# Layer 1's output product: from two f32 products per tile to six products of rounded halves

**Profiler page.** How to read it: one execution, slowest core, us unless ns; L and a number is a source line. 1 busy time by engine, 2 the same in 40 slices (tenths; PEclk the granted TensorE clock), 3 DMA queues, 4 the chain that set the end, 5 groups by cost and what they waited for, 6 DMA issues and landing times. The chain is left out here.

```text
span 884.8 us, 16848 instructions
## 1 busy us (share of the span) xinstructions
PE 848.7 (96%) x6067; PEld 759.5 (86%) x6067; DVE 688.4 (78%) x1306; ACT 524.4 (59%) x946; POOL 173.4 (20%) x187
## 2 busy tenths in 40 slices
PE   4989999899999999999999999999989999999998
PEld 3778999789999989898989999998887887879877
DVE  6788777565788887878787878785779989899864
ACT  4644454466556464656566564746487688576780
POOL 1000000230020211111111202003506155262202
PEclk9999999999999999999999999999999999999999
DMA  8302000184466657574838484742202022031101
GB/s 286 132 1 94 4 1 2 39 275 156 138 195 223 217 200 240 178 258 153 284 125 285 126 283 141 269 163 59 72 1 72 26 73 72 3 111 30 48 1 49
DMA packets 77396, 112.42 MB, mean 127 GB/s; under 512 B 7552, under 2 KB 64192, under 8 KB 77344
## 3 DMA queue, kind: packets, MB, share of 16 engines
q1 hardware_dynamic: 70864, 94.03, 31.5%
q0 software_dynamic: 6480, 17.70, 6.8%
HBM read 94.02 MB, written 17.69 MB: 126 GB/s over the span
## 5 line engine op out<-in xcount | busy, mean ns | idle before, releaser
L1337 ACT ACTIVATE h<-ps,b1T 128x512 f32<-128x512 f32 (+1 forms) x160 | 90.4, 588 | 125.5 <-PE ps L1201 125.2
L1199 PE MATMUL ps<-w2h,hh 128*128 128x256 f32 x568 | 162.8, 287 | 0.0
L1201 PE MATMUL ps<-w2h,hl 128*128 128x256 f32 x568 | 160.7, 283 | 0.0
L1200 PE MATMUL ps<-w2l,hh 128*128 128x256 f32 x568 | 160.6, 283 | 0.0
L1442 DVE TENSOR_TENSOR hl<-h,hh 128x512 fp32r<-128x512 f32 x124 | 85.5, 690 | 71.0 <-ACT hh L1341 62.7
L117 POOL DMA_INDIRECT rows<-xn_rows,row_tokens x49 | 49.4, 1007 | 461.4 <-PE ps L1207 309.7
L1199 PE MATMUL ps<-xTh,w1h 128*128 128x512 f32 (+1 forms) x320 | 110.6, 346 | 2.4 <-DVE xTl L1384 2.4
L1199 PEld LDWEIGHTS ps<-w2h,hh 128*128 128x128 f32 x568 | 108.6, 191 | 2.4 <-DVE hl L1442 0.2
L1200 PEld LDWEIGHTS ps<-w2l,hh 128*128 128x128 f32 x568 | 108.7, 191 | 2.0
L1200 PE MATMUL ps<-xTl,w1h 128*128 128x512 f32 (+1 forms) x320 | 110.4, 345 | 0.0
L1201 PE MATMUL ps<-xTh,w1l 128*128 128x512 f32 (+1 forms) x320 | 109.8, 343 | 0.0
(11 more groups left out here) (327 smaller groups left out, 2143.1 us busy)
## 6 DMA issues: line engine op xcount, KB each, us to landing
raw<-in_L_ffn_W SPq DMA_DIRECT2D x30, 1024.0 KB, 5.1
raw_odd<-in_L_ffn_W SPq DMA_DIRECT2D x28, 1024.0 KB
expert_out<-y SPq DMA_DIRECT2D x11, 512.0 KB
shared<-in_L_ffn_b SPq DMA_DIRECT2D x9, 512.0 KB
b2row<-in_L_ffn_b SPq DMA_DIRECT2D x29, 128.0 KB, 8.7
x_acc<-in_L_attn_x SPq DMA_DIRECT2D x3, 1024.0 KB, 9.0
xn_rows<-raw SPq DMA_DIRECT2D x3, 1024.0 KB, 4.4
out<-x_acc SPq DMA_DIRECT2D x3, 1024.0 KB
```

The costliest lines, as they stand in the source:

```text
L1199: pe.matmul(out, ah, bh, start=start, stop=False, skip_group_check=True)
L1200: pe.matmul(out, ah, bl, start=False, stop=False, skip_group_check=True)
L1201: return pe.matmul(out, al, bh, start=False, stop=stop, skip_group_check=True)
L1337: op = act.activation(h32[:, at, cols], ps[:, slot, cols], ACT.Relu, bias=s.b1T[:, ds(e * HC + w * tile.chunks + n, 1)])
```

**Starting point.**

| | before |
|---|---|
| median of three executions | 887.64 us |
| the profiled execution, its time | 886.6 us |
| its span | 884.8 us |
| TensorE (PE) busy | 848.7 us, 96% |
| VectorE (DVE) busy | 688.4 us, 78% |
| ScalarE (ACT) busy | 524.4 us, 59% |
| mean granted TensorE clock | 0.998 |

**Computes.**

```
xn  = layernorm(x)
qkv = xn @ W_qkv                       # 16 heads of 16; rope on q and k
q_feat, k_feat = elu(q * SCALE) + 1, elu(k) + 1
kv    = einsum('bhtd,bhtv->bhdv', k_feat, v)
denom = maximum(einsum('bhtd,bhd->bht', q_feat, k_feat.sum(2)), 1e-6)
att   = einsum('bhtd,bhdv->bhtv', q_feat, kv) / denom
attention = att @ W_out                # the product that is changed
mix = sigmoid(xr @ W_r.T) * (square(relu(xk @ W_k.T)) @ W_v.T)   # xr, xk: xn mixed with the token before
out = x + attention + mix
```

**Modification.** W_out is loaded later, into the last tiles of `att`, and is split in the first sequence into a rounded half `wouth` (ScalarE) and a low half `woutl` (VectorE). ScalarE's copy of the turned attention now writes the rounded half `oTh`; VectorE subtracts that from PSUM and writes the low half into `xh`, the buffer of the tokens' rounded halves. The output product makes six products per tile. In VectorE's program the measuring of the next sequence's second half stands behind the last two divisions instead of ahead of them, and its scales behind the subtractions. `den` lies in a shared buffer.

```diff
--- before.py
+++ after.py
@@ -1477,7 +1477,7 @@
     HD = rope_cos.shape[1]
     HP = P // HD
     NG = BT // 2
-    LOADS = 1 + 2 * DC + 2
+    LOADS = 2 * DC + 2
     HB = T // 2
     ps = s.ps
     with ExitStack() as ctx:
@@ -1506,7 +1506,7 @@
         xkT, xrT = s.mixed
         feat = sb("feat", [P, BT, 2 * D])
         act_k, gate = sb("act_k", [P, DC, T]), sb("gate", [P, BT, D])
-        oT, att = sb("oT", [P, DC, T]), sb("att", [P, BT, D])
+        oTh, att = sb("oTh", [P, DC, T], F32R), sb("att", [P, BT, D])
         prob = qk[:, :, :, :].rearrange("p u j e -> p u (j e)")
         ah, al, wh, wl = (s.folded[:, n] for n in range(4))
         row_sum, row_inv, neg_max = sb("row_sum1", [P, BT]), sb("row_inv1", [P, BT]), sb("neg_max1", [P, BT])
@@ -1518,7 +1518,8 @@
         kv = sb("kv", [P, DC, P + HP])
         same_head, head_of = sb("same_head", [P, P]), sb("head_of", [P, HP])
         picked = sb("picked", [P, BT, K], U32)
-        wout = sb("wout", [P, DC, D])
+        wout = att[:, BT - DC:, :]
+        wouth, woutl = sb("wouth", [P, DC, D], F32R), sb("woutl", [P, DC, D], F32R)
 
         wqkvh, wqkvl = sb("wqkvh", [P, DC, 3 * D], F32R), sb("wqkvl", [P, DC, 3 * D], F32R)
         xh = sb("xh1", [P, DC, T], F32R)
@@ -1526,7 +1527,7 @@
         wT = sb("wT", [P, 3, DC, D])
         mu, rest_of_mu = sb("mu", [P, 2, DC]), sb("rest_of_mu", [P, 2, DC])
         cos, sin = sb("cos", [P, BT, HD]), sb("sin", [P, BT, HD])
-        den = sb("den", [P, 2, 2, DC, HP])
+        den = s.shared[:, 0, 0:4 * DC * HP].rearrange("p (u j c h) -> p u j c h", u=2, j=2, c=DC)
 
         loaded, const_ready, weights_turned, weights_ready, passed = (sem(n) for n in (
             "loaded", "const_ready1", "weights_turned", "weights_ready", "passed1"))
@@ -1540,6 +1541,7 @@
         k_mm, k_out, squared, r_mm, gate_ready = (sem(n) for n in ("k_mm", "k_out", "squared", "r_mm", "gate_ready"))
         qT_mm, qT_ready, kv_mm, kv_ready, v_mm, gated = (sem(n) for n in (
             "qT_mm", "qT_ready", "kv_mm", "kv_ready", "v_mm", "gated"))
+        wout_loaded, wout_hi, wout_lo, oT_lo = (sem(n) for n in ("wout_loaded", "wout_hi", "wout_lo", "oT_lo"))
         nd_mm, den_step, att_ready, att_turned, oT_ready = (sem(n) for n in (
             "nd_mm", "den_step", "att_ready", "att_turned", "oT_ready"))
         wh_ready, wl_ready, xh_ready, xl_ready = (sem(n) for n in ("wh_ready1", "wl_ready1", "xh_ready1", "xl_ready1"))
@@ -1606,13 +1608,14 @@
 
         @block.sync
         def _(sp):
-            sp.dma_start(wout[:, :, :], W_out.rearrange("(c p) e -> p c e", p=P)).then_inc(loaded, 16)
             for n, m in enumerate((mu_r, mu_k)):
                 for c in range(DC):
                     sp.dma_start(mu[:, n, c:c + 1], m[c * P:(c + 1) * P].rearrange("(p a) -> p a", a=1)
                                  ).then_inc(loaded, 16)
             sp.dma_start(cos[:, :, :], rope_cos.rearrange("(i p) f -> p i f", p=P)).then_inc(loaded, 16)
             sp.dma_start(sin[:, :, :], rope_sin.rearrange("(i p) f -> p i f", p=P)).then_inc(loaded, 16)
+            sp.wait_ge(attended, ATTENDED + NS + 2)
+            sp.dma_start(wout, W_out.rearrange("(c p) e -> p c e", p=P)).then_inc(wout_loaded, 16)
             rows_out = out.rearrange("b (i p) d -> b p i d", p=P)
             for b in range(B - 1):
                 sp.wait_ge(final, NG * b + NG)
@@ -1898,7 +1901,7 @@
 
                     pe.wait_ge(att_ready, NG * b + 2 * (h + 1))
                     if h:
-                        pe.wait_ge(oT_ready, 4 * b + 2)
+                        pe.wait_ge(oT_lo, 4 * b + 2)
                     for c in range(DC):
                         for i in range(4):
                             mm = pe.transpose(ps[:, 2 + c, tile_of(i)], att[:, 4 * h + i, tile_of(c)], s.ident[:, :])
@@ -1906,11 +1909,14 @@
 
                 def project_out(h):
 
-                    pe.wait_ge(oT_ready, 4 * b + 2 * (h + 1))
+                    pe.wait_ge(wout_lo, 1)
+                    pe.wait_ge(oT_lo, 4 * b + 2 * (h + 1))
                     for n in (2 * h, 2 * h + 1):
                         for j in range(2):
-                            mm = product(ps[:, 4 + n, j * D:(j + 1) * D], lambda c: oT[:, c, tile_of(2 * n + j)],
-                                         lambda c: wout[:, c, :])
+                            at = tile_of(2 * n + j)
+                            mm = product_of_parts(ps[:, 4 + n, j * D:(j + 1) * D], lambda c: oTh[:, c, at],
+                                                  lambda c: xh[:, c, at], lambda c: wouth[:, c, :],
+                                                  lambda c: woutl[:, c, :])
                         mm.then_inc(out_mm, 1)
 
                 pe.wait_ge(squared, 4 * b + 4)
@@ -2053,6 +2059,9 @@
                     at = act_k[:, m, h * HB:(h + 1) * HB]
                     act.activation(at, at, ACT.Square).then_inc(squared, 1)
 
+                if first:
+                    act.wait_ge(wout_loaded, 16)
+                    act.activation(wouth[:, :, :], wout[:, :, :], ACT.Copy).then_inc(wout_hi, 1)
                 relu(0)
                 features(NG - 1)
                 for n in range(1, 4):
@@ -2077,7 +2086,7 @@
                     if m == 2 and not last:
                         deviation(b + 1, 1)
                     act.wait_ge(att_turned, 4 * b + m + 1)
-                    act.activation(oT[:, c, h * HB:(h + 1) * HB], ps[:, 2 + c, :], ACT.Copy).then_inc(oT_ready, 1)
+                    act.activation(oTh[:, c, h * HB:(h + 1) * HB], ps[:, 2 + c, :], ACT.Copy).then_inc(oT_ready, 1)
                     if m == 3 and not last:
                         normalized(b + 1, 1)
                 if not last:
@@ -2250,6 +2259,10 @@
                     turn_by_position(n)
                     feature(n - 1)
                 feature(NG - 1)
+                if first:
+                    dve.wait_ge(wout_hi, 1)
+                    V.tensor_tensor(woutl[:, :, :], wout[:, :, :], wouth[:, :, :].bitcast(F32), ALU.subtract
+                                    ).then_inc(wout_lo, 1)
 
                 def apply_gate(n):
                     dve.wait_ge(v_mm, NG * b + n + 1)
@@ -2291,10 +2304,20 @@
                 divide(1)
                 apply_gate(2)
                 apply_gate(3)
+
+                def turned_attention_lo(h):
+                    for c in range(DC):
+                        dve.wait_ge(oT_ready, 4 * b + 2 * h + c + 1)
+                        at = slice(h * HB, (h + 1) * HB)
+                        V.tensor_tensor(xh[:, c, at], ps[:, 2 + c, :], oTh[:, c, at].bitcast(F32), ALU.subtract
+                                        ).then_inc(oT_lo, 1)
+
+                turned_attention_lo(0)
+                divide(2)
+                divide(3)
                 if not last:
                     measure(b + 1, 1)
-                divide(2)
-                divide(3)
+                turned_attention_lo(1)
                 if not last:
                     scales(b + 1, 1)
                 for n in range(NG):
```

**Estimate beforehand.** At the end of each layer 1 sequence, TensorE and then a short hand-over were taken to bound the kernel. 887.6 + 9 (three hand-overs) + 0.4 (last sequence) = 897; predicted 896.8 us, range 892.5 to 900.

**After the run.** The kernel now needs 1.2% more time.

The changed kernel takes 898.78 us (median of four executions, 896.28 to 899.18) against 887.85 us (887.51 to 888.29) of the kernel before beside it: 10.9 us more, a ratio of 1.0115 with an interval of 1.0101 to 1.0130 (the quotient of the two medians is 1.0123). It is slower. The profiled execution has a span of 897.4 us against 884.8.

What follows compares the result with a forecast made beforehand.

Steps and rivals of the forecast that it cites:

- three hand-overs: Layer 1, between sequences: the next qkv product starts near 717.7 rather than 714.71, 3.0 us later each, +9 us.
- +0.4 in the last sequence: Layer 1's last sequence, with no next one: 0.9 us of added wait per half against 1.3 us saved.
- The shorter product: Output product: a token tile goes from 0.86 to 0.70 us, about 5 us less over 32 tiles, 1.3 per sequence.
- The walk through the hand-over: First hand-over: measuring ends 709.5, deviation 709.8, copies 710.9, subtractions 711.8, scales 712.2, normalization 714.3; qkv product near 717.7.
- The order on ScalarE: Hand-over: the deviation, which reads the measuring, stands ahead of the second half's copies; it ends at 709.8, they at 710.9.
- The split of W_out: ScalarE, once: splitting W_out adds 0.6 us, perhaps hidden.
- The way to the other side: Measuring ahead of second half's copies: 5 us saved against some 2 unhidden, about 884.5; faster by over 0.2%: chance 0.07.

Runs made afterwards that it cites:

- the first four experiments: Changed kernel without subtractions 0.9976, with deviation behind copies 1.0063, with measuring first again 1.0125; kernel before with only measuring moved behind divisions 1.0000; beside 888.61 us.

**Why the prediction was right.**

**The main cause.** The kernel got 10.9 us slower (887.85 to 898.78 us) because VectorE's four subtractions per sequence stand in the one chain that the end of a sequence hangs on. With them left out and all else kept, the kernel took 886.29 us where the kernel before took 888.61, a ratio of 0.9976 against the 1.0115 of the change: the subtractions are worth 12.4 us. They run for eight pairs of 1.29 us, 10.3 us in sum, 2.6 per sequence. In the traces they lengthened the first two sequences by 3.1 and 3.0 us, and so by more than they run: at the first hand-over the normalization starts 2.6 us later with them (714.36 instead of 711.74), and the split of the next sequence's tokens, ahead of its qkv product, takes 2.31 us instead of 1.93. They lengthened the third by 4.9, of which about 1.5 belong to a stretch at half clock; and the last, which prepares nothing, by 1.6.

**Direction and size.** Forecast was a slower kernel, 896.8 us in a range of 892.5 to 900; measured were 898.78. The sum had three hand-overs (the stretches from the end of one sequence to the next one's qkv product) of +3.0 us each and +0.4 in the last sequence (its terms, twice 0.9 us of wait less 1.3 saved, make 0.5). The traces show +2.7, +2.7 and +4.0, and +0.6. The third holds about 1.5 us of something else, told below; without it each hand-over cost 2.5 to 2.7, a little less than forecast.

**The shorter product.** The estimate of 1.3 us saved per sequence, 5 in all, came from 0.43 us for an f32 matmul of 256 columns and 0.12 for one of rounded halves. In the changed trace the 24 products of a half take 2.95 us where the f32 products took 3.56, so 1.2 us per sequence: nearly as forecast. The Trainium skill, "FP8 and Floating Point Precision", section "TensorE Precision Notes", has true FP32 as four passes through the array. The 0.43 us against 0.12, 3.6 times as long, are in line with that.

**The walk through the hand-over.** The forecast followed the first hand-over step by step, and each step came where it was forecast to within 0.5 us. With the 2.6 us taken off by which the whole trace had shifted ahead of layer 1, the measuring ended at 709.3 (forecast 709.5), the deviation at 709.6 (709.8), the copies at 710.6 (710.9), the subtractions at 711.4 (711.8), the normalization at 713.9 (714.3), and the next qkv product started at 717.4 (717.7). Of the overestimate, 0.2 us was there at the end of the measuring (the two divisions ahead of it were taken as 1.33 us each and took 1.28), another 0.2 came with the copies and the second half's subtractions, and 0.15 was given back behind the normalization, where 3.4 us were forecast and 3.55 measured.

**The order on ScalarE.** That the deviation stands ahead of the second half's copies, and so makes them wait for the measuring, was named as a link. It is one: with the deviation moved behind the copies, TensorE's wait for the subtractions fell from 1.68 to 0.79 us, the qkv products came 0.9 us closer together, and the kernel took 894.25 us beside 888.61 of the kernel before (ratio 1.0063). It isn't the whole, since the subtractions and the scales then wait for VectorE itself, which is measuring. With the scales moved ahead of the subtractions it took 894.60 us beside 887.08 of the kernel before (1.0080). And the measuring put back ahead of the divisions gave 900.06 us beside 888.61 (1.0125), no gain.

**The split of W_out.** Forecast as perhaps hidden. ScalarE's 0.61 us and VectorE's 0.68 us fall in the first sequence, which grew by the same 2.7 us as the second: no cost is seen.

**The way to the other side.** The forecast held that, if the measuring had found room, the 5 us of products would count against some 2 of subtractions, about 884.5 us. That was sized wrongly. With the subtractions gone altogether and the measuring in its old place, the kernel took 885.98 us beside 887.08: a gain of 1.1 us between the medians, 1.8 by the ratio of 0.998. That is without any subtraction, so the 5 us are not there to be had. At three of four sequence ends the chain does not run through the second half's product but through ScalarE's copies and normalization, and the first half's product is no longer the last thing that the second half's copies hang on: TensorE now waits 0.32 us for VectorE's last division. In that kernel a sequence gets at most 0.45 us shorter instead of 1.2, and only the last one gets 1.0 shorter. TensorE is busy 96% of the span before, yet its saving has no way to the end there.

**What was missed.** A stretch at half clock in layer 1: with the change the third sequence took 60.3 us where the second took 58.8. The granted clock was 0.66 and 0.77 in the two stretches of 3 us from 779 on, right after TensorE had been busy for 1.11 of 3 us. The forecast had no term for it, about 1.5 us (1.3 if the 0.2 us by which the third sequence is longer in the kernel before is taken off). From the first qkv product to the end of the span it is 226.9 us before and 236.9 with the change, 10.0 more where 9.4 were forecast. Without the stretch it would be 8.5 to 8.7. So the hand-overs were put a little too high, the stretch that nobody foresaw made up for it, and that the two come out so near each other is in part luck; the direction and the path do not hang on it. One execution of the change was traced, and whether the others had such a stretch in layer 1 is not known.

The remaining 2.6 us between the two profiled executions arose before layer 1 began. The eight kernels traced here start layer 1's first qkv product between 657.9 and 660.7 us, and the kernel before is the earliest; with only the place of its measuring in layer 1 changed it started that product at 659.8.

**What to carry to other kernels.**

Low halves made by a vector engine from what another engine has just copied out are a link between two products, not work beside them: count them at full length where nothing else is ready for TensorE. Before shortening a product, look at what the chain of waits does behind it. If it goes on through a copy and a normalization that do not need the product, as here between sequences, the saving stops at that point. And when work is moved behind other work on one engine, follow it into the program order of the engine that reads it: a step of 0.3 us that waited for the moved measuring held back copies that did not need it.

**What was not expected of the hardware.**

The granted clock fell after short waits, and not each time. With the change TensorE had two waits of 1.7 and 1.8 to 2.0 us at each of three hand-overs, for the second half's subtractions and for the next sequence's tokens, and the clock fell at the second alone. With the measuring put first these waits were 0.79 and 1.8 to 2.0 us, and it fell at the first and the third. The waits at the first:

```profile
714.94 0.35 PE L1725 MATMUL ps<-wouth,oTh 128*128 128x256 f32 x1 [0.79 <-DVE xh L2312]
...
720.76 0.50 PE L1725 MATMUL ps<-wqkvh,xh 128*128 128x512 f32 x1 [1.84 <-DVE folded L2108]
```

With the deviation behind the copies these two waits were of the same length, 0.79 and 1.8 to 2.0 us, and it fell nowhere in layer 1; there the wait for the first half's subtractions was 0.4 to 0.7 us instead of 1.7 to 1.9. Nor did it fall with the scales first, at waits of 1.7 and 1.4 to 1.5 us. What decides between these cases was not tried. One stretch cost about 1.5 us (60.3 against 58.8 us).

The Trainium skill, "TensorE: Matmul & The Clock Gate", section "What's actually happening", says that the number of matmuls which run in the slow state at a kernel's start varies between runs of the same kernel. The traces agree, early in the kernel and in code that no kernel here changes: from 22 to 25 us the granted clock was 1.00 in the kernel before and 0.50 in the one without subtractions.

In the routing stage of layer 0, which no kernel here changes either, the clock also fell, after TensorE had been busy for 1.06 to 1.07 of 3 us. Granted clock of TensorE from 178 us on, kernel before:

```profile
178.00:181.00 3.00, 3.00 (x12) 0.77 1.03 397
181.00:184.00 3.00, 3.00 (x17) 1.00 1.09 338
```

and with the change:

```profile
178.00:181.00 3.00, 3.00 (x9) 0.50 1.03 393
181.00:184.00 3.00, 3.00 (x11) 0.73 1.09 343
```

The stretch was longer in the second. The first store of an expert's result was issued at 203.45 us before and at 204.91 with the change, so 1.5 us of the 2.6 by which its trace reached layer 1 later were there behind the routing; where the other 1.1 arose was not followed up. The kernel before shows a spread by itself: beside the first four experiments its executions had mean clocks of 0.992 to 0.998 and took 886.67 to 890.02 us. The two do not go in step, as both of these times have a mean clock of 0.996. So of the 12.6 us between the two profiled spans, 2.6 are not laid to the change; which executions get the longer stretch was not followed up.

A subtraction of VectorE between two tiles in SBUF took longer beside GpSimd's additions. With the change, the two splits of the next sequence's tokens and GpSimd's additions, in the timeline:

```profile
715.01 3.79 POOL L1686 TENSOR_TENSOR x_acc<-x_acc,gate 128x512 f32<-128x512 f32 x3 [21.92 <-DVE x_acc L2329]
...
717.63 1.71 DVE L2108 TENSOR_TENSOR folded<-xnT,xh 128x512 fp32r<-128x512 f32 x1 [1.05 <-ACT xh L1966]
```

The first split took 1.71 us, until past the end of the additions (718.80), and the pair together 2.31, so the second, behind their end, added only 0.60. That the additions are the cause is not shown: no run took the additions away, and how much of the hand-over they cost was not tried.
